# Gamma scaling moved to ScalarE, and the residual summed by adding transfers

### Which function is being tuned?

```python
xn = _layernorm(x)
x = x + _L0_attn_ref(xn, ...) + _L0_ffn_ref(xn, ...)

# _L0_attn_ref; its x is xn
q, k = phi(q), phi(k)                    # phi(t) = exp(-0.5 t^2), after rmsnorm and qkv
kv = einsum('bhnd,bhne->bhde', k, v)
z = 1.0 / (einsum('bhnd,bhd->bhn', q, k.sum(2)) + 1e-06)
out = einsum('bhnd,bhde,bhn->bhne', q, kv, z)
attn = einsum('bnc,oc->bno', out, proj_w) + proj_b
x = x + gamma * attn
xn2 = _rmsnorm(x, scale2)
hdd = gelu(einsum('bnc,hc->bnh', xn2, conv1_w) + conv1_b)
mlp = einsum('bnh,ch->bnc', hdd, conv2_w) + conv2_b
return x + gamma * mlp

# _L0_ffn_ref
h = silu(fp4_linear(x, w_gate)) * fp4_linear(x, w_up)   # blocks of 16 rounded to FP4
return fp4_linear(h, w_down)
```

### What was edited?

ScalarE multiplies the projection weights (p, 8 tiles) and the conv2 weights (c, 16 tiles) by gamma, per partition, as items of the kv beats. For this both come in their natural layout, are stored scaled as bf16, and are read back by transposing transfers. ScalarE, not GpSimd, normalises the own rows in the proj beats. In the last 20 kv beats the own rows are copied from HBM to HBM, and the conv2 bias times gamma is added to them by a transfer; in the proj beats each result is added to them by another. The bias matmul of conv2 is left out.

```diff
-    folds = [('w', kc) for kc in range(8)] + [('p', r) for r in range(8)]
+    folds = [('w', kc) for kc in range(8)]
+    gammas = [('p', r) for r in range(8)] + [('c', r) for r in range(16)]
...
-            if kind == 'kv' and k in dve and items and items[-1].beat == b:
+            if kind == 'kv' and k in dve and any(
+                    it.beat == b and it.kind in dve for it in items[-2:]):
                 break
...
+        if kind == 'kv' and a > T_all // 3 and gammas:
+            items.append(Item(*gammas.pop(0), b))
+            cp -= 0.6
...
# sync
         def xT_load(n):
...
             else:
-                sp.wait_ge(G_row, 2)
                 sp.wait_ge(P_tr, 4)
...
+        def pj_load(j):
+            for r in range(8):
+                it = item_of['p', r]
+                sp.wait_ge(L_st[it.slot], it.store)
+            sp.wait_ge(P_k, 2 * T_all)
+            engine.dma_start(pj[j][:], d_pjf[:, j * 128:(j + 1) * 128],
+                             transpose=True).then_inc(L_pj, 16)
+
+        def c2_load(m):
+            for r in range(16):
+                it = item_of['c', r]
+                sp.wait_ge(L_st[it.slot], it.store)
+            sp.wait_ge(P_pj, 2 * T_own)
+            for k in range(7):
+                sp.wait_ge(L_oa[k], oa_all[k])
+            engine.dma_start(c2[m][:], d_c2f[:, m * 128:(m + 1) * 128],
+                             transpose=True).then_inc(L_c2, 16)
...
             elif kind == 'fin':
-                for kc in range(8):
-                    engine.dma_start(pj[kc][:], d_pjf[kc * 128:(kc + 1) * 128, :]
-                                     ).then_inc(L_pj, 16)
                 for t in range(4):
                     xo_load(t)
+                for j in range(8):
+                    pj_load(j)
...
+            if 0 < b - first_beat['unit'] < 5:
+                for m in range(4):
+                    c2_load(4 * (b - first_beat['unit'] - 1) + m)
...
# ScalarE
+            else:
+                g = it.r if it.kind == 'p' else it.r // 2
+                ac.wait_ge(L_job[sl], it.load)
+                ac.wait_ge(L_const[4], 16)
+                if it.before:
+                    ac.wait_ge(L_st[sl], it.before)
+                engine.activation(out[sl][:], val[sl][:], AF.Copy, scale=gcol[:, g:g + 1]
+                                  ).then_inc(A_fold, 1)
...
+        def own_x(t):
+            ac.wait_ge(L_xo[t % 7], 16 * (t // 7 + 1))
+            ac.wait_ge(V_own, T_own // 2)
+            engine.activation(xo[t % 7][:], xo[t % 7][:], AF.Identity, bias=own_n[:, t:t + 1],
+                              scale=own_r[:, t:t + 1]).then_inc(A_own, 1)
...
             elif kind == 'proj':
...
+                if a + 1 < T_own:
+                    own_x(a + 1)
                 if a >= 1:
                     row_rms(a - 1)
...
# GpSimd
-        def x_norm(t):
...
-            engine.tensor_scalar(x1[t % 3][:], xk[:], own_r[:, t:t + 1],
-                                 own_n[:, t:t + 1], ALU.mult, ALU.add).then_inc(G_n, 1)
-
-        def x_sum(t):
+        def own_copy(t):
+            rows = slice(t * 128, (t + 1) * 128)
+            engine.dma_start(d_oa[rows, :], d_x[OG0 * 512 + t * 128:OG0 * 512 + (t + 1) * 128, :]
+                             ).then_inc(L_ox, 16)
+
+        def own_bias(t):
+            rows = slice(t * 128, (t + 1) * 128)
+            gp.wait_ge(L_ox, 16 * (t + 1))
+            gp.wait_ge(L_c2r, 16)
+            engine.dma_start(d_oa[rows, :], d_c2r.partition_broadcast(128), accum_op=ALU.add
+                             ).then_inc(L_oc, 16)
+
+        def x_store(t):
             gp.wait_ge(V_x1, 2 * t + 2)
-            gp.wait_ge(G_n, t + 1)
-            k = xo_buf[t]
-            engine.tensor_tensor(xo[k][:], x1[t % 3][:], xo[k][:], ALU.add
-                                 ).then_inc(G_xo, 1)
-            gp.wait_ge(G_xo, t + 1)
-            engine.dma_start(d_oa[t * 128:(t + 1) * 128, :], xo[k][:]
-                             ).then_inc(L_oa[k], 16)
-
-        def c2_fold(f):
...
-            engine.tensor_tensor(c2[f - 16][:], cst[fold_st[f]][:], gam[:], ALU.mult
-                                 ).then_inc(G_c2, 1)
+            gp.wait_ge(L_oc, 16 * T_own)
+            engine.dma_start(d_oa[t * 128:(t + 1) * 128, :], xo[t % 7][:], accum_op=ALU.add
+                             ).then_inc(L_oa[t % 7], 16)
...
# TensorE, conv2
-                pe.wait_ge(G_c2, 16)
+                pe.wait_ge(L_c2, 256)
...
-                    engine.matmul(B[6 + hh][:], ones1[:], gc2b[:, hh * 512:(hh + 1) * 512],
-                                  start=False, stop=True).then_inc(P_c2, 1)
+                    mm.then_inc(P_c2, 1)
```

More of the change, by code:

```diff
@@ L99, in make_plan @@
     dve = {'g': 6.0, 'u': 6.0, 'd': 6.0}
-    pool = {'g': 3.2, 'u': 3.2, 'd': 3.2, 'p': 3.6, 'w': 0.6}
+    pool = {'g': 3.2, 'u': 3.2, 'd': 3.2, 'p': 1.2, 'w': 0.6, 'c': 1.2}
     stat = [stat_beat(p) for p in range(T_all // 2)]
@@ L147, in make_plan @@
             room -= 1
+        if kind == 'kv' and a > T_all // 3 and gammas:
+            items.append(Item(*gammas.pop(0), b))
+            cp -= 0.6
         cd = min(cd, 8.0)
         cp = min(cp, 10.0)
-    assert not jobs, jobs
+    assert not jobs and not gammas, jobs
     return beats, items
@@ L171, in build_nc @@
     d_gamma = din('gamma', [1, C])
+    d_gcol = din('gamma_c', [128, 8])
     d_pb = din('proj_b', [1, C])
@@ L174, in build_nc @@
     d_qkvT = din('qkv_wT', [C, 3 * C])
-    d_projT = din('proj_wT', [C, C])
+    d_proj = din('proj_w', [C, C])
     d_c1T = din('conv1_wT', [C, HID])
-    d_c2T = din('conv2_wT', [HID, C])
+    d_c2 = din('conv2_w', [C, HID])
     d_wg = din('w_gate', [IFF, C])
@@ L183, in build_nc @@
     d_y = nc.dram_tensor('y', [S_core, C], F32, kind='ExternalOutput').ap()
+    d_c2r = dtmp('c2r', [1, C], F32)
     d_xq = dtmp('xqd', [S_core, C], BF16)
@@ L194, in build_nc @@
     d_pjf = dtmp('pjf', [C, C], BF16)
+    d_c2f = dtmp('c2f', [C, HID], BF16)
     beats, items = make_plan(T_all, T_own)
@@ L229, in build_nc @@
             it.q = n_quant
-        if it.kind in 'gudxhp':
+        if it.quant:
             n_pool += 1
             it.pool = n_pool
-        if it.kind == 'w':
+        if it.kind in 'wpc':
             n_fold += 1
@@ L248, in build_nc @@
     hitem = {a: item_of['h', a] for a in unit_order}
[L252 to L256, removed]
+    fold_st = [f % 6 for f in range(16)]
+    fold_last = [max(f for f in range(16) if fold_st[f] == k) for k in range(6)]
     fold_loads, fold_ops = {}, {}
     f, b = 0, first_beat['unit']
-    for k in [2, 4] + [3] * 4 + [2] * 7:
+    for k in [2, 4, 4, 3, 3]:
         if f == 0:
@@ L267, in build_nc @@
         f += k
[L268 to L273, removed]
+    assert f == 16, f
     es = ExitStack()
@@ L287, in build_nc @@
     L_xn = sems('l_xn1_', 4)
-    L_const = sems('l_const', 5)
+    L_const = sems('l_const', 6)
     L_id = sem('l_ident')
@@ L293, in build_nc @@
     L_pj = sem('l_pj')
-    L_xo = sems('l_xo', 6)
-    L_oa = sems('l_oa', 6)
+    L_xo = sems('l_xo', 7)
+    L_oa = sems('l_oa', 7)
+    L_ox = sem('l_ox')
+    L_oc = sem('l_oc')
+    L_c2r = sem('l_c2r')
     L_xn2 = sems('l_xn2_', 2)
@@ L299, in build_nc @@
     L_cw = sems('l_cw', 6)
+    L_c2 = sem('l_c2')
     L_x2T = sem('l_x2T')
@@ L323, in build_nc @@
     A_z = sem('a_z')
+    A_own = sem('a_own')
     A_sq = sem('a_sq')
@@ L393, in build_nc @@
     c1bc = lin('c1bsb', [128, 16], F32)
-    gam = lin('gamsb', [128, C], F32)
+    gcol = lin('gcol', [128, 8], F32)
+    grow = lin('grow', [1, C], F32)
     ones1 = lin('ones1sb', [1, 128], BF16)
     gpb = lin('gpb', [1, C], BF16)
-    gc2b = lin('gc2b', [1, C], BF16)
     eps6 = lin('eps6', [128, 1], F32)
@@ L438, in build_nc @@
                A0 + (156 * KB + 2080 * i if i < 2 else 20 * KB)) for i in range(3)]
-    rowt = at('rowt', [1, C], F32, A0 + 40 * KB)
+    rows = [at(f'rows{i}', [1, C], F32, A0 + (24 + 4 * i) * KB) for i in range(2)]
     ident = at('ident', [128, 128], BF16, A0 + 44 * KB)
@@ L446, in build_nc @@
     pj = [at(f'pj{kc}', [128, C], BF16, A0 + (80 + 2 * kc) * KB) for kc in range(8)]
-    xo = [at(f'xo{i}', [128, C], F32, A0 + (96 + 4 * i if i < 4 else 40 + 4 * i) * KB)
-          for i in range(6)]
+    xo = [at(f'xo{i}', [128, C], F32, A0 + (96 + 4 * i if i < 4 else 132 + 4 * i) * KB)
+          for i in range(7)]
     qsq = [at(f'qsq{i}', [128, 512], F32, A0 + (136 + 2 * i) * KB) for i in range(2)]
@@ L451, in build_nc @@
     xn2 = [at(f'xn2_{i}', [128, C], BF16, A0 + (144 + 2 * i) * KB) for i in range(2)]
-    x1 = [at(f'x1_{i}', [128, C], F32, A0 + (148 + 4 * i) * KB) for i in range(3)]
     RG = (112, 64)
@@ L509, in build_nc @@
     n_pairs = n_unit_pairs
+    oa_all = [16 * len(range(k, T_own, 7)) for k in range(7)]
     NQ = 8 * NGO
@@ L537, in xo_load @@
         def xo_load(t):
-            k = xo_buf[t]
-            if xo_use[t] > 16:
-                sp.wait_ge(L_oa[k], xo_use[t] - 16)
```

(124 more changed lines are left out.)

13 lines of the change are left out of this document (5 added, 8 removed).

### What did one profiled run look like?

The page is one execution under the profiler, slowest core; times in us unless marked ns, Lnnn a source line. Parts: engine busy times, 40 slices in busy tenths (PEclk is TensorE's granted clock), DMA queues, the critical chain, the costliest instruction groups (busy, mean ns, idle before and its releaser), DMA issues.

```text
span 1475.3 us, 20701 instructions; the slowest of 8 cores (1464.7 to 1475.3 us)
## 1 busy us (share of the span) xinstructions
PE 1342.7 (91%) x6496; PEld 611.6 (41%) x6496; DVE 1054.7 (71%) x1256; ACT 689.0 (47%) x1017; POOL 543.6 (37%) x474
## 2 busy tenths in 40 slices
PE   2799999888899999888778879999999999999998
PEld 1344444433444444333233334444444456444443
DVE  3588888788999993798469999899798966111111
ACT  4477768555688867666272433235324522300000
POOL 3324343555433341467626563444343332100000
PEclk9999999999999999999989989999999999999999
DMA  9698889878654339589982635534434169895981
GB/s 280 202 241 216 253 241 189 235 205 205 194 140 132 85 97 250 132 211 236 237 274 90 155 107 135 153 93 108 108 115 121 51 118 190 175 190 138 185 176 72
DMA packets 273867, 248.39 MB, mean 168 GB/s; under 512 B 224848, under 2 KB 224864, under 8 KB 273760
## 3 DMA queue, kind: packets, MB, share of 16 engines
q1 hardware_dynamic: 234768, 113.85, 37.5%
q0 software_dynamic: 30928, 108.05, 23.0%
q10 hardware_dynamic: 8064, 25.17, 5.9%
HBM read 129.56 MB, written 64.49 MB: 132 GB/s over the span
## 4 chain that ended last, share of the span: by engine, by line
PE 44%; DVE 18%; DMA 15%; issue 12%; ACT 4%; POOL 3%; SPq 2%; DVEq 0%; ACTq 0%; POOLq 0%
PE ps L1470 15%; PE ps L1517 8%; PE ps L1499 8%; PE ps L1488 5%; DVE val L1034 5%; DMA val<-w_gate 4%; DVE scl L1019 4%; DMA xn2d<-xn 3%; PE ps L1317 3%; DMA val<-w_up 3%; PE ps L1350 2%; DVE scl L1022 2%; SPq L607 2%; DVE bnb L985 2%; POOL out L1186 2%
## 5 line engine op out<-in xcount | busy, mean ns | idle before, releaser
L1317 PE MATMUL ps<-w,xT 128*128 128x512 bf16 x2048 | 468.1, 386 | 42.6 <-ACT vext L790 21.9
L1186 POOL TENSOR_TENSOR out<-val,scl 128x1024 bf16<-128x1024 f32 x126 | 246.0, 1952 | 520.5 <-DVE val L1037 520.3
L1470 PE MATMUL ps<-rg,xqT 128*128 128x512 bf16 (+1 forms) x1536 | 316.4, 366 | 31.3 <-DVE val L1130 29.6
L1317 PEld LDWEIGHTS ps<-w,xT 128*128 128x128 bf16 x2048 | 199.3, 99 | 283.7 <-issue 69.1
L1470 PEld LDWEIGHTS ps<-rg,xqT 128*128 128x128 bf16 x1536 | 150.1, 99 | 193.2 <-issue 47.7
L1027 DVE TENSOR_TENSOR val<-val,inv 128x1024 f32<-128x1024 f32 x126 | 186.4, 1480 | 13.9 <-DVE inv L1025 0.9
L814 ACT ACTIVATE mag<-val 128x1024 f32<-128x1024 f32 x126 | 132.5, 1052 | 107.5 <-DVE val L1027 104.7
L1037 DVE SCALAR_TENSOR_TENSOR val<-mag,val 128x1024 f32<-128x1024 f32 x126 | 167.9, 1332 | 13.8 <-DVE val L1034 0.9
L1034 DVE SCALAR_TENSOR_TENSOR val<-mag,val 128x1024 f32<-128x1024 f32 x126 | 167.3, 1328 | 12.3 <-ACT mag L814 12.3
L1019 DVE TENSOR_REDUCE scl<-val 128x64 f32<-128x1024 f32 x126 | 152.0, 1206 | 29.0 <-DMA val<-w_gate 15.3
L1517 PE MATMUL ps<-wd,hqT 128*128 128x512 bf16 x704 | 154.0, 382 | 2.1 <-DMA hqT<-hqd 2.1
(11 more groups left out here) (91 smaller groups left out, 1227.2 us busy)
## 6 DMA issues: line engine op xcount, KB each, us to landing
xb<-x_all SPq DMA_DIRECT2D x64, 512.0 KB, 5.6
cst<-conv_wT SPq DMA_DIRECT2D x32, 512.0 KB, 7.0
val<-w_gate POOLq DMA_DIRECT2D x22, 512.0 KB, 6.0
val<-w_up POOLq DMA_DIRECT2D x22, 512.0 KB, 6.1
val<-w_down POOLq DMA_DIRECT2D x22, 512.0 KB, 5.1
hqd<-out POOLq DMA_DIRECT2D x44, 256.0 KB, 2.9
xo<-x_all SPq DMA_DIRECT2D x16, 512.0 KB, 6.3
oad<-xo POOLq DMA_DIRECT2D x16, 512.0 KB, 5.8
```

The costliest lines, as they stand in the source:

```text
L1186: engine.tensor_tensor(blk(out[sl][:]), blk(val[sl][:]), scl[sl][:].unsqueeze(2).broadcast_to([128, 64, QB]), ALU.mult).then_inc(G_out, 1)
L1317: mm = engine.matmul(bank[:], xt[:, kc, i * 128:(i + 1) * 128], wq_[part, kc][:, hh * 512:(hh + 1) * 512], start=kc == 0, stop=kc == 7)
L1470: mm = engine.matmul(bank[:, 0:w], xqT[kc][:, t * 128:(t + 1) * 128], ring[occ % 2][m][kc][:, 0:w], start=kc == 0, stop=kc == 7)
```

### What were the times without the change?

| what | value |
|---|---|
| median of 3 runs | 1479.37 us (1472.65 to 1490.36) |
| the profiled execution's time | 1477.23 us |
| its span on the slowest core | 1475.3 us |
| TensorE busy | 1342.7 us (91%) |
| VectorE busy | 1054.7 us (71%) |
| ScalarE busy | 689.0 us (47%) |
| GpSimd busy | 543.6 us (37%) |
| ScalarE, one 128x1024 magnitude / one normalisation | 1052 / 1241 ns |
| VectorE, one block-scale step (L1022) | 550 ns |
| bytes read from and written to HBM | 129.56 and 64.49 MB |

### What did the forecast say?

TensorE, busy for 91% of the span, was taken to pace the kernel. The terms -8 (bias matmuls) -15 (waits) -3 (transposed loads) +10 (ScalarE) gave -16 us, so 1463 us, range 1438 to 1488.

### Faster or slower?

In the profiled executions the slowest cores' spans are 1674.7 and 1475.3 us, 199.4 us apart; the medians of the eight cores' spans are 1645.4 and 1467.9 us.

The account below looks back on a forecast made before the run.

Parts of the forecast that it names:

- 10 us as the whole loss: Key/value and projection stages: ScalarE's 24 scalings and 16 normalisations add 5 us of new waits in each stage.
- The strongest way to the other side: Crowded DMA and ScalarE queues, scalings waiting for loads, late projection weights: about 1500 us; slower by over 1% had chance 0.19.
- late projection weights: Within the slower case: late loads of the projection weights cost 15 us more.
- VectorE held up by GpSimd: Projection stage: a VectorE step of 0.55 us mean took 3.11 us, read as held up by a GpSimd operation.
- the waits from which I expected 15 us back: TensorE's waits for normalised numerators (projection, 15.8 us) and gated product (unit stage, 29.6 us): 15 of 45 us back.
- 8 us for the matmuls: Second convolution: dropping 32 bias matmuls saves 0.2 to 0.3 us each, 6 to 10 us, on the path.
- the early transposed loads: Early transposed loads no longer wait for the gamma rows: 3 of TensorE's 6.0 us wait for xT saved.

### Why was the prediction wrong?

**The main cause.** The kernel is slower because work that was moved off GpSimd was moved onto two resources that could not take it beside what they had: the slots and the DMA engines. First, the 24 gamma scalings share six slots with the FP4 items, and the slots' turn of load, scale, round and product (15.8 us in the trace) then stands in every beat instead of every second: +90 us in 16 beats. With two buffers of their own for these scalings, and nothing left out, those beats fell from 233.8 to 145.8 us, the last 22 key/value beats from 234.1 to 210.7 us, and the kernel to 1567.87 us. Second, the adding transfers crowd the DMA engines, whose mean busy share in the last 22 key/value beats rose from 0.44 to 0.82 (core 0). With own buffers in place and the bias transfers issued later, taking out the 16 bias transfers alone brought these beats from 238.2 to 158.2 us and the kernel from 1582.35 to 1491.94 us. Plain stores in place of adding ones brought the projection stage from 140.3 to 121.0 us, its length before.

**The step that failed: 10 us as the whole loss.** The sum's only loss was 10 us of new waits for ScalarE, argued from the length of its new instructions (24 scalings of 1.05 us and 16 normalisations of 1.24 us). Those were not the loss: with all 40 kept, the scalings in buffers of their own, and copies, bias transfers and adding left out, every key/value and projection stage was within 9 us of the kernel before, and the kernel took 1466.05 us. Two costs stood at nothing in the sum: the slots that the scalings occupy (90 us in 16 beats and 23 us behind them) and the engine time of the adding transfers (80.0 us in the last 22 key/value beats and 19.3 us in the projection stage, when each was taken out).

**The strongest way to the other side was named, but with the slots at a quarter of their cost, and with the wrong waiter.** I wrote that busier job slots crowd the queues and that each of the 24 scalings waits about 1 us for its load, 24 us in all. The slots cost 90 us, and it was VectorE that waited, 115.4 us in these beats, for loads of FP4 weights that are issued late because a gamma item has the slot. For late projection weights I had put 15 us. Of the 69.8 us lost in the last 22 key/value beats, 23.4 went with own buffers for the scalings; the other 46.4 stayed until the bias transfers were out. Of the 32.7 us lost in the projection stage, plain stores account for the 19.3 us above, and the rest is not isolated: with own buffers alone the stage took 162.7 us, and with the bias transfers issued later as well 140.3 us. Late projection weights were not isolated either: the way to the projection, 41.2 us before and 58.2 us changed, took 56.4 and 58.9 us with either of these two edits alone and 43.0 us with both.

**Right as a mechanism, worth nothing there: VectorE held up by GpSimd.** I had read one long block-scale step of VectorE in the projection stage, 3.11 us, as held up by GpSimd. It was: in the kernel before these steps took 899 ns in the median beside a GpSimd elementwise instruction and 194 to 319 ns without one, and in the projection stage their median fell from 1349 to 195 ns. The Trainium skill, on the page SBUF — State Buffer, section Who interferes with whom, says that tensor_scalar can enter VectorE's two-port modes, in which VectorE and GpSimd hold a shared port pair by turns and the other is blocked; the trace agrees, with these numbers. But the projection stage did not get shorter by it: with plain stores it took 121.0 us against 120.7 before. ScalarE waits there for the stores of the normalised row (23.0 us on core 0 with plain stores, 15.3 us before), and of the waits from which I expected 15 us back, only the one in the unit stage fell.

**The part that came out: the later stages.** The bias matmuls of the second convolution (12.3 us busy before) are gone, and TensorE's wait for the gated product in the unit stage fell from 29.6 to 17.8 us. The later stages are 23.0 us shorter; I had counted 8 us for the matmuls and a share of 15 for the waits.

**Right, but too small: the early transposed loads.** I counted 3 us from loads that no longer wait for the gamma rows. The 6.0 us wait of TensorE for the first of them is gone; on the slowest cores the matmuls that add the third beat's keys and values start 7.4 us after those of the second instead of 15.7. Beat 25 starts 8.9 us earlier in the median of the eight cores (239.8 against 248.7 us). Only the slowest core gives it back, in one later beat of 16.7 us instead of 7.4.

**What stays open.** Whether the bias transfers are so dear through the adding or through their source, one row of HBM read 128 times, was not tried apart. The records of single packets (4 KB, core 0) tell a part of it. In the projection stage plain stores took 159 ns in the median and adding ones 327 ns. In the late key/value beats 1485 packets took 300 to 350 ns, again 327 in the median, and without the bias transfers only 93 did. So adding doubles the usual packet for either source; 128 packets of 327 ns would be 2.6 us of all sixteen engines for one transfer, by estimate. The rest of the 5.6 us lies in longer packets (1032 of over 350 ns, against 303 without the bias transfers), and why they are long stays open.

### What carries over to other kernels?

Before you move an item into a rotation of buffers, write down how many beats a buffer has until it comes round, and compare that with the turn of load, work and release in the trace: instruction times say nothing of it, and an idle engine can be the wrong place all the same. Price an adding transfer by the time that its queue takes of the DMA engines, not by its bytes, and not as free because no engine computes. And do not trust a wait at the head of the chain until a run has taken it away: here, when the bias transfers were issued four beats later, GpSimd's wait for copies fell from 132.2 to 10.4 us and the stage did not shorten.

### What did the runs show of the hardware?

- Adding transfers of 512 KB with the row repeated from HBM took 5.6 us of all sixteen DMA engines each, with what they slowed of their queue's other packets; copies from HBM to HBM of the same size took 1.8 us. The Trainium skill, on the page DMA: Bandwidth & Descriptors, section Rules for kernel authors, says that an accumulate reads its destination and writes it later; the trace agrees in direction, 53.5 against 32.2 us for the same bytes in the projection stage, and 327 against 159 ns for a packet.
- Other transfers became late with them, whichever engine issued them: GpSimd's loads of gate weights landed after 29.0 instead of 5.8 us, SyncE's transposed loads after 19.2 instead of 12.6 us, and VectorE waited 56.1 instead of 0.4 us for SyncE's loads of x. The same page of the Trainium skill, section Issuing engines are not separate DMA queues, says that all of them run on the same 16 engines and interleave; the trace agrees, with these numbers.
- Waiting has a second price. In beats 25 to 41 of the changed kernel, where TensorE stood still 17 times for 87.3 us in all, the granted clock was 0.80 of full speed, a mean over stretches at its two levels (1.2 and 2.4 GHz, 0.5 and 1.0 in the records). It was 1.00 in the 49 us ahead of them, where TensorE was busy for 48.44 us, and 0.95 in these beats of the kernel before. The 2048 key/value matmuls were busy for 501.6 us against 468.1 us over the whole stage.
